# Head of a local-attention and scan kernel: image transposed in quarters, drift products and loads reordered, normalisation in three parts

### Which function is being tuned?

```python
x = x + _L0_conv_ref(_gn(x), Wq, bq, Wk, bk, Wv, bv, Wo, bo)      # x: 16 x 32 x 32 x 96, f32
x = x + _L1_conv_ref(_gn(x), A, Bv, Cv, Dv, res_scale)

def _gn(v, G=32, eps=1e-05):                  # over the image and the 3 channels of a group
    g = v.reshape(B_, H_, W_, G, C_ // G)
    m = jnp.mean(g, axis=(1, 2, 4), keepdims=True)
    s = jnp.var(g, axis=(1, 2, 4), keepdims=True)
    return ((g - m) / jnp.sqrt(s + eps)).reshape(v.shape)

# _L0_conv_ref: attention of each pixel over its 3 x 3 window, 8 heads of 32;
# kv_in holds the 96 channels of the window's pixels and two offsets (dists)
q = jnp.einsum('bxyc,chd->bxyhd', x, Wq) + bq
k = jnp.einsum('bxykc,chd->bxykhd', kv_in, Wk) + bk
v = jnp.einsum('bxykc,chd->bxykhd', kv_in, Wv) + bv
scores = jnp.einsum('bxyhd,bxykhd->bxyhk', q, k) * scale
attn = jax.nn.softmax(scores, axis=-1)
o = jnp.einsum('bxyhk,bxykhd->bxyhd', attn, v)
return jnp.einsum('bxyhd,hdc->bxyc', o, Wo) + bo

# _L1_conv_ref: h_t = h_{t-1} @ A + Bv * x_t, y_t = Cv * h_t + (Dv + res) * x_t,
# along rows, columns and the two diagonals, summed
```

### What does the change do?

The first image is transposed, measured and drained in four quarters of two blocks instead of two halves, with four banks; its group statistics go to `v_ps` instead of `job_ps`, and no longer wait for a drain. `wo` is loaded from ScalarE's queue instead of SyncE's. An exponential of one column is run on ScalarE at the start. The three drift steps stand between pieces of padding ahead of the first keys, and use one bank; the padding is 14 calls' worth instead of 18. Both first key products come before the first queries. Image 0 is normalised in three parts (rows 0 to 5, 5 to 13, 13 to 32), and what reads it waits for the parts that it needs. The second windows are copied in slot 1 instead of 0, and the second pair of values is made in slot 0 instead of 1. Three memsets of GpSimd come before its inverse root instead of after it.

```diff
--- before.py
+++ after.py
@@ -91,8 +91,8 @@
     V_KEYS = KC * max(r1 - r0 for r0, r1 in V_ROWS)
-    WIN_SLOTS = [-1, 0, 3, 7, 8, 10]
-    V_SLOTS = [0, 1, 1, 2, 4, 5, 7, 8, 9, 10, 11, 12]
+    WIN_SLOTS = [-1, 1, 3, 7, 8, 10]
+    V_SLOTS = [0, 0, 1, 2, 4, 5, 7, 8, 9, 10, 11, 12]
     EPS, SCALE = 1e-5, float(depth) ** -0.5
@@ -103,7 +103,8 @@
     PLACES = ("early", "mid", "late", "end")
-    JOBS = {(-1, n): job for n, job in enumerate([("XT", 0, 0), ("XT", 0, 1), ("G1", 0), ("K", 0, 0, 0), ("K", 0, 0, 1)])}
+    XT_JOBS = [4, 2]
+    JOBS = {(-1, n): job for n, job in enumerate([("XT", 0, u) for u in range(XT_JOBS[0])] + [("G1", 0), ("K", 0, 0, 0), ("K", 0, 0, 1)])}
     JOBS |= {(0, "early"): ("K", 0, 1, 0), (0, "mid"): ("K", 0, 1, 1), (1, "mid"): ("K", 0, 2, 0), (2, "early"): ("K", 0, 2, 1),
@@ -162,7 +163,7 @@
         k_bd = sb("k_bd", [P, 2, 2, 2, HP * WP])
-        stats1 = sb("stats1", [C, 2, 6])
+        stats1 = sb("stats1", [C, XT_JOBS[0], 6])
         gn1 = sb("gn1", [C, 4])
@@ -183,6 +184,7 @@
         blank = sb("blank", [P, P])
+        first_exp = sb("first_exp", [P, 1])
         minus_half = sb("minus_half", [C, 1])
@@ -238,10 +240,14 @@
-        NORM_ROWS = [(0, 2 * BR + 1), (2 * BR + 1, H)]
-        BANK_OF = {("XT", 0, 1): score_banks[0], ("K", 0, 0, 1): pt_ps, ("K", 0, 1, 1): scan_ps} | {("K", 1, part, 1): scan_ps for part in range(len(K_ROWS[1]))}
+        NORM_ROWS = [[(0, BR + 1), (BR + 1, 3 * BR + 1), (3 * BR + 1, H)], [(0, 2 * BR + 1), (2 * BR + 1, H)]]
+        def parts_to(i, row):
+            return (len(NORM_ROWS[0]) if i else 0) + next(n + 1 for n, (_, r1) in enumerate(NORM_ROWS[i]) if min(row, H) <= r1)
+        BANK_OF = {("XT", 0, 1): score_banks[0], ("XT", 0, 2): score_banks[1], ("XT", 0, 3): qt_ps, ("G1", 0): v_ps, ("K", 0, 0, 1): pt_ps, ("K", 0, 1, 1): scan_ps} | {("K", 1, part, 1): scan_ps for part in range(len(K_ROWS[1]))}
@@ -407,8 +413,6 @@
             sp.dma_start(pos, ins["rows"][:, heads * depth:]).then_inc(drift_in, 16)
-            for hg in range(2):
-                sp.dma_start(wo[2 * depth * hg:2 * depth * (hg + 1)], ins["wo"].rearrange("(r n) (g c) -> n g r c", r=2, g=2)[:, hg]).then_inc(drift_in, 16)
             sp.dma_start(fixed_in[:, P:], ins["constants"][:, P:]).then_inc(mask_in, 16)
@@ -460,7 +464,7 @@
                 after(pe, ot_ready, s - 3)
-                pe.wait_ge(xp_ready, 2 * i + (1 if n < 2 else 2))
+                pe.wait_ge(xp_ready, parts_to(i, BR * (n + 1)))
                 src = xp_img[i][:, 1 + BR * n:1 + BR * n + BR, 1:W + 1].rearrange("p r (b c) -> p r b c", c=BC)
@@ -539,14 +543,15 @@
                     i, u = job[1:]
-                    for j in range(NJ // 2):
-                        jj = u * (NJ // 2) + j
+                    n = NJ // XT_JOBS[i]
+                    for j in range(n):
+                        jj = u * n + j
                         done = nc.tensor.transpose(bank[0:C, P * j:P * j + P], by_token[:, i, C * jj:C * jj + C], ident)
...
                 else:
-                    done = group_statistics(bank, stats1 if job[0] == "G1" else stats2[:, job[1]])
+                    done = group_statistics(bank, stats1[:, 0:XT_JOBS[job[1]]] if job[0] == "G1" else stats2[:, job[1]])
                 done.then_inc(job_done, 1)
@@ -563,11 +568,11 @@
                 elif job[0] == "G1":
-                    pe.wait_ge(stats1_done, 2 * (i + 1))
+                    pe.wait_ge(stats1_done, sum(XT_JOBS[:i + 1]))
                 elif job[0] == "G2":
...
                 elif job[0] == "K":
-                    pe.wait_ge(xp_ready, 2 * i + 2)
+                    pe.wait_ge(xp_ready, parts_to(i, sum(K_ROWS[i][job[2]]) - 1))
                 run_job(job)
@@ -609,6 +614,22 @@
+            def drift_sources():
+                pe.wait_ge(drift_in, DRIFT_IN)
+                for g in range(2):
+                    done = nc.tensor.transpose(op_ps[:, 2 * g:2 * g + 2], wv_rows[:, P * g:P * g + P], ident[0:2, 0:2])
+                done.then_inc(drift_done, 1)
+            def drift_product():
+                pe.wait_ge(drift_made, 1)
+                for g in range(2):
+                    done = nc.tensor.matmul(op_ps[0:2, P:P + C], wv_pos[:, g, :], wo[:, g, :], start=(g == 0), stop=(g == 1))
+                done.then_inc(drift_done, 1)
+            def drift_lines():
+                pe.wait_ge(drift_made, 2)
+                nc.tensor.matmul(op_ps[0:C, 2 * P:2 * P + W + H], drift[:, :], pos[:, :], start=True, stop=True).then_inc(drift_done, 1)
             def keep_busy(n, bank):
@@ -616,37 +637,31 @@
             pe.wait_ge(blank_zeroed, 1)
-            keep_busy(7, pt_ps)
+            keep_busy(6, pt_ps)
             pe.wait_ge(norm_in, 16)
-            for u in range(2):
-                pe.wait_ge(x_halves[u], 16)
+            for u in range(XT_JOBS[0]):
+                pe.wait_ge(x_halves[2 * u // XT_JOBS[0]], 16)
                 run_job(("XT", 0, u))
-            keep_busy(4, pt_ps)
+            keep_busy(2, pt_ps)
+            pe.wait_ge(members_made, 1)
+            pe.wait_ge(stats1_done, XT_JOBS[0])
+            run_job(("G1", 0))
+            keep_busy(1, pt_ps)
+            drift_sources()
+            keep_busy(2, pt_ps)
+            drift_product()
+            keep_busy(2, pt_ps)
+            drift_lines()
+            keep_busy(1, pt_ps)
             pe.wait_ge(act_drained, drains_to(("XT", 0, 0)))
-            pe.wait_ge(members_made, 1)
-            pe.wait_ge(stats1_done, 2)
-            run_job(("G1", 0))
-            keep_busy(4, pt_ps)
-            pe.wait_ge(drift_in, DRIFT_IN)
-            for g in range(2):
-                done = nc.tensor.transpose((op_ps, qt_ps)[g][:, 0:2], wv_rows[:, P * g:P * g + P], ident[0:2, 0:2])
-            done.then_inc(drift_done, 1)
-            keep_busy(2, pt_ps)
-            pe.wait_ge(drift_made, 1)
-            for g in range(2):
-                done = nc.tensor.matmul(scan_ps[0:2, 0:C], wv_pos[:, g, :], wo[:, g, :], start=(g == 0), stop=(g == 1))
-            done.then_inc(drift_done, 1)
-            keep_busy(1, pt_ps)
             pe.wait_ge(weights_in, 16)
...
             run_job(("K", 0, 0, 0))
+            run_job(("K", 0, 0, 1))
             queries(0)
-            run_job(("K", 0, 0, 1))
-            pe.wait_ge(drift_made, 2)
-            nc.tensor.matmul(op_ps[0:C, 0:W + H], drift[:, :], pos[:, :], start=True, stop=True).then_inc(drift_done, 1)
             for s in range(SLOTS):
@@ -722,7 +737,7 @@
                 r0, r1 = V_ROWS[part]
-                act.wait_ge(xp_ready, 2 * i + 2)
+                act.wait_ge(xp_ready, parts_to(i, r1 - 1))
                 after(act, v_done, V_PAIRS * (g - 1))
@@ -766,9 +781,10 @@
                 if job[0] == "XT":
-                    u = job[2]
-                    dst = x_cm[:, :].rearrange("c (p j) -> c p j", j=NJ)[:, :, u * (NJ // 2):(u + 1) * (NJ // 2)]
-                    src = bank[0:C, :].rearrange("c (j p) -> c p j", p=P)
+                    _, i, u = job
+                    n = NJ // XT_JOBS[i]
+                    dst = x_cm[:, :].rearrange("c (p j) -> c p j", j=NJ)[:, :, u * n:(u + 1) * n]
+                    src = bank[0:C, 0:P * n].rearrange("c (j p) -> c p j", p=P)
                     nc.scalar.activation(dst, src, ACT.Copy).then_inc(act_drained, 1)
@@ -781,7 +797,7 @@
                 if job == ("XT", 1, 0):
-                    act.wait_ge(xp_ready, 2)
+                    act.wait_ge(xp_ready, len(NORM_ROWS[0]))
                     act.wait_ge(res_ready, 1)
@@ -810,6 +826,13 @@
+            def drift_lines():
+                act.wait_ge(scan_in, SCAN_IN)
+                act.wait_ge(drift_done, 3)
+                terms = op_ps[0:C, 2 * P:2 * P + W + H]
+                nc.scalar.activation(lines[:, 0:W], terms[:, 0:W], ACT.Identity, bias=bovec)
+                nc.scalar.activation(lines[:, W:W + H], terms[:, W:W + H], ACT.Copy).then_inc(lines_made, 1)
             def out_copy(i, u):
@@ -818,16 +841,20 @@
             act.dma_start(by_token[:, 0, half], x_v[0][:, half]).then_inc(x_halves[0], 16)
-            act.wait_ge(stats1_done, 1)
-            drain_job(("XT", 0, 0))
-            act.wait_ge(stats1_done, 2)
-            drain_job(("XT", 0, 1))
+            for hg in range(2):
+                act.dma_start(wo[2 * depth * hg:2 * depth * (hg + 1)], ins["wo"].rearrange("(r n) (g c) -> n g r c", r=2, g=2)[:, hg]).then_inc(drift_in, 16)
+            act.wait_ge(blank_zeroed, 1)
+            nc.scalar.activation(first_exp[:, :], blank[:, 0:1], ACT.Exp)
+            for u in range(XT_JOBS[0]):
+                act.wait_ge(stats1_done, u + 1)
+                drain_job(("XT", 0, u))
             act.wait_ge(drift_done, 1)
             for g in range(2):
-                done = nc.scalar.activation(wv_pos[:, g, :], (op_ps, qt_ps)[g][:, 0:2], ACT.Copy)
+                done = nc.scalar.activation(wv_pos[:, g, :], op_ps[:, 2 * g:2 * g + 2], ACT.Copy)
             done.then_inc(drift_made, 1)
```

(26 more changed lines are left out.)

### What did one profiled run look like?

One profiled execution on the slowest core, in us unless ns is written; L12 is line 12 of the kernel. 1 busy time (PEld: TensorE's weight loads), 2 busy tenths in 40 slices (PEclk: granted clock), 3 DMA queues, 4 the chain that ended last, 5 costly groups with the idle time before them and its releaser, 6 DMA issues.

```text
span 112.2 us, 3985 instructions; the slowest of 8 cores (111.4 to 112.2 us)
## 1 busy us (share of the span) xinstructions
PE 103.1 (92%) x1613; PEld 84.0 (75%) x1613; DVE 71.9 (64%) x181; ACT 64.8 (58%) x133; POOL 44.6 (40%) x53
## 2 busy tenths in 40 slices
PE   6989999699999979999989999899988999899970
PEld 6978667488788867868967888576966888679960
DVE  0345562456679678666664858887656878966860
ACT  0072978549745636778467668737454326693951
POOL 7008689702030547320312157230323007568840
PEclk9999999999999999999999999999999999999998
DMA  2754000531530025000530044230300000000033
GB/s 70 179 102 132 0 6 2 141 101 44 147 89 10 3 75 138 4 6 0 132 94 21 21 107 121 63 75 21 90 6 0 9 3 0 0 0 9 0 140 140
DMA packets 10164, 6.45 MB, mean 58 GB/s; under 512 B 1337, under 2 KB 9913, under 8 KB 10146
## 3 DMA queue, kind: packets, MB, share of 16 engines
q1 hardware_dynamic: 10002, 6.00, 20.1%
q10 hardware_dynamic: 144, 0.20, 0.6%
HBM read 1.36 MB, written 0.79 MB: 19 GB/s over the span
## 4 chain that ended last, share of the span: by engine, by line
PE 65%; ACT 8%; DVE 6%; DMA 6%; SPq 5%; issue 5%; DVEq 2%; POOL 1%; ACTq 0%
PE v_ps L478 7%; PE op_ps L502 7%; PE qt_ps L467 6%; DMA v_sb<-v_tok 6%; SPq L426 5%; PE score_ps L457 5%; PE pt_ps L615 5%; PE job_ps L547 5%; PE scan_ps L601 4%; PE pt_ps L489 4%; PE score_ps L601 4%; PE op_ps L526 4%; ACT state L792 3%; PE qt_ps L601 2%; PE scan_ps L547 2%
## 5 line engine op out<-in xcount | busy, mean ns | idle before, releaser
L1139 POOL TENSOR_TENSOR probs<-probs,mx 128x480 f32<-128x480 f32 (+1 forms) x17 | 16.0, 943 | 45.1 <-DVE mx L906 45.0
L900 DVE TENSOR_TENSOR probs<-score_ps,fixed_in 128x480 f32<-128x480 f32 (+1 forms) x17 | 10.6, 624 | 9.4 <-PE score_ps L457 9.4
L748 ACT ACTIVATE v_tok<-v_ps 120x512 f32<-120x512 f32 (+1 forms) x12 | 7.2, 599 | 9.7 <-PE v_ps L478 7.1
L478 PE MATMUL v_ps<-weights,xw 99*120 99x256 f32 (+1 forms) x48 | 12.5, 384 | 0.1
L739 ACT ACTIVATE q_sb<-qt_ps 128x256 f32<-128x256 f32 x16 | 6.2, 386 | 10.4 <-PE qt_ps L467 10.3
L502 PE MATMUL op_ps<-v_sb,pt_sb 128*32 128x66 f32 x480 | 10.1, 223 | 1.6 <-issue 1.0
L502 PEld LDWEIGHTS op_ps<-v_sb,pt_sb 128*32 128x32 f32 x480 | 7.7, 108 | 4.9 <-issue 4.2
L467 PE MATMUL qt_ps<-xp,weights 99*128 99x128 f32 x64 | 11.0, 294 | 0.0
L906 DVE TENSOR_REDUCE mx<-probs 128x8 f32<-128x480 f32 (+1 forms) x17 | 10.6, 622 | 0.5
L734 ACT ACTIVATE probs<-probs 128x480 f32<-128x480 f32 (+1 forms) x17 | 9.8, 577 | 1.8 <-POOL probs L1139 1.8
L457 PE MATMUL score_ps<-k_bd,q_sb 64*32 64x120 f32 x512 | 10.6, 270 | 0.1
(11 more groups left out here) (138 smaller groups left out, 211.6 us busy)
## 6 DMA issues: line engine op xcount, KB each, us to landing
v_sb<-v_tok SPq DMA_DIRECT2D x24, 123.8 KB, 2.6
out<-by_token SPq DMA_DIRECT2D x4, 192.0 KB, 1.9
v_sb<-v_tok SPq DMA_DIRECT2D x8, 82.5 KB
by_token<-in_x SPq DMA_DIRECT2D x1, 384.0 KB, 4.5
v_sb<-v_tok SPq DMA_DIRECT2D x8, 41.2 KB
weights<-in_weights SPq DMA_DIRECT2D x1, 297.0 KB
by_token<-in_x ACTq DMA_DIRECT2D x1, 192.0 KB, 3.0
by_token<-in_x SPq DMA_DIRECT2D x1, 192.0 KB, 3.6
```

What stands on the lines that cost most here:

```text
L478: done = nc.tensor.matmul(dst, xw[:, g % 2, 2 * pair + t, 0:KC * (r1 - r0)], wv.rearrange("c (j e d) -> c e j d", e=2, d=depth), start=Tru ...
L900: nc.vector.tensor_tensor(by_bank(probs[:, s % 2, heads_of(g), 0:NK], g), scores_of(g), by_bank(mask[:, heads_of(g)], g), ALU.add)\
L1139: nc.gpsimd.tensor_tensor(scores, scores, mx[:, s % 2, heads_of(g)].unsqueeze(2).broadcast_to(list(scores.shape)), ALU.subtract)\
```

### What were the times without the change?

| what | value |
|---|---|
| time, median of 3 executions | 113.61 us (113.56 to 114.14) |
| the profiled execution | 113.71 us, span 112.2 us on the slowest core |
| spans of the 8 cores | 111.4 to 112.2 us |
| PE busy | 103.1 us, 92% of the span |
| DVE, ACT, POOL busy | 71.9, 64.8, 44.6 us |
| chain that ended last | PE 65%, ACT 8%, DVE 6%, DMA 6%, SPq 5% |

### Did it help?

Run time went up by 4.5%.

| | before | after |
|---|---|---|
| time, median of 4 executions each | 113.87 us (113.56 to 114.14) | 118.97 us (118.85 to 119.28) |
| ratio, 95% interval | | 1.0451 (1.04 to 1.0503) |
| the profiled execution | 113.71 us | 118.85 us |
| span of its slowest core | 112.2 us | 117.1 us |

The account below looks back on a forecast made before the run. A chain across the engines was taken to bound the first 22 us, TensorE the rest. Terms: 113.6 - 1.0 (head) - 0.8 (wait at the first weighted sum) = 111.8 us, range 111.0 to 113.0.

Parts of the forecast that it names:

- The group statistics start 1.0 us earlier: First link of the head: statistics write another bank, skip ScalarE's drain and begin near 6.3 us instead of 7.29.
- The normalisation begins near 8.4 us: VectorE's normalisation of image 0 in the head: start near 8.4 us instead of 9.41, first, smaller part ending near 8.7.
- TensorE reaches the first keys near 9.6 us: End of the head's chain: first key product near 9.6 us instead of 10.65, counted as 1.0 us saved.
- The 0.96 us wait ahead of the first weighted sum goes: TensorE at 20.76 us: values' second pair comes a slot earlier, so most of the wait goes; 0.8 us counted.
- What the head saves reaches the end almost whole: After the head: later work is a queue on TensorE, not a wait for something fixed in time, so savings carry through.
- The strongest way to end slower: Head: less padding and more gaps keep TensorE slow, doubling roughly 3 us of products; about 114.8 us; slower by over 0.5%: 0.05.

### Why the kernel became slower, and which steps of the forecast held

The main cause: in the new order TensorE asks for the drift sources, two small products that need five loads, at 7.1 to 7.8 us, before the loads are complete (7.5 to 8.9 us over the cores), and stands idle there for 0.25 to 1.9 us. On the four cores that idled 1.0 us or more, its granted clock fell to 0.50, the 1.2 GHz level: at 8.0 to 8.6 us on cores 2, 4 and 7, still in the wait (on core 2 only 0.4 us into it), and near 11 us on core 0, 2 us after the wait. On core 7, the slowest, the stretch from 8 to 10 us has a mean of 0.65 and that from 22 to 24 us one of 0.94, with 0.50 between, so the clock was low for about 13.6 us (1.4 + 12 + 0.24). Core 3 idled 0.32 us there and kept 2.4 GHz. Against it core 7 was 7.1 us late at the scores of the second slot: 1.2 us are the later landing and about 6.0 us the low clock. At the end it was 7.2 us behind (117.1 against 109.9 us).

Two runs show the cause. With the three small loads of the rows issued ahead of the weights and nothing else altered, the changed kernel took 112.68 us, 1.0% less than before, with every core's mean clock at 0.996 or more in the profiled execution. With the same three loads issued last in the kernel before, that kernel took 119.67 us. The first shows that the loss goes when these loads come early, the second that their coming late is enough for it. It isn't the only idle stretch that can do it: with the loads of `wo` put back in their old place, one core lost its clock after a wait of 1.19 us for the second half of the image.

The Trainium skill, "TensorE: Matmul & The Clock Gate", Part 1, says that the array's throttled state is the default and activity releases it, and that in three measured kernels the gate's events were at half and full rate only. The trace agrees: the first padding products took 239 ns each, later ones 124 ns, and the fallen cores show 0.50 and nothing between.

The steps of the forecast, one by one:

- *The group statistics start 1.0 us earlier, near 6.3 us, as they no longer wait for ScalarE's drain.* Held: 6.23 us on core 3 and 6.28 on core 7, from 7.29.
- *The normalisation begins near 8.4 us.* Held: 8.46 us on core 3, from 9.41.
- *TensorE reaches the first keys near 9.6 us, 1.0 us earlier, since about as many drift products and padding stand before them.* This is the step that failed. It counted the instructions ahead of the keys and not what they wait for. In the trace of before the loads were complete at 7.1 to 8.2 us and TensorE asked at 8.6 to 9.2 us, so no row showed a wait; but the margin was only 0.7 to 1.5 us. The new order asks about 1.5 us earlier, which uses it up, and the loads came 0.6 us later on average besides. The waits and the low clock put the keys at 13.3 us on core 7. Even without a wait the term was too large. With the rows loaded first, the keys began 0.4 us earlier than before on average over the cores. On core 3 of that run the statistics began at 6.53 us instead of 7.29, but from there to the keys it took 3.69 us instead of 3.36 (before: core 1).
- *The 0.96 us wait ahead of the first weighted sum goes, for 0.8 us.* Held, and a little more: on core 3 the queries ahead of it run to 20.31 us and the weighted sum starts at that moment. With the rows loaded first, the first weighted sum came 1.4 us earlier on average than before (20.3 against 21.7 us), 1.0 us more than the keys.
- *What the head saves reaches the end almost whole.* Held. In the same run the fifteenth weighted sum also came 1.4 us earlier (83.8 against 85.2 us), and the spans were 110.1 us on average, against 111.8 us before. The time itself fell by 1.3 us where 1.8 had been summed, mainly because the keys gained 0.4 us and not 1.0.
- *The strongest way to end slower: gaps and thin padding leave TensorE at its slow rate in the head, for 114.8 us*, with all ways to end slower given a chance of 0.05. The slow rate was named, but tied to the padding and priced at 3 us of products. It was triggered by a wait for data, and it outlasted the head: 13.6 us at half clock. It was also thought of as one risk per kernel. It strikes core by core, and the slowest sets the time: the changed kernel had four or five slow cores in every execution.

Two rivals fell as main causes. Putting the loads of `wo` back on SyncE's queue left the kernel at 118.91 us, though it did bring image 1's load back behind the rest and had the five loads complete 0.3 us earlier on average. And thinner padding or the new order of keys, queries and values can't be it alone, since the run with the rows first has both. Whether thinner padding makes a core more likely to fall over the same wait is not shown: with the old padding cores kept their clock over 1.47 us and less and fell from 1.57 us on, with the thin padding they fell over 1.01 and 0.68 us but one kept it over 1.27 us. The Trainium skill, "DMA: Bandwidth & Descriptors", section "Issuing engines are not separate DMA queues", says that a second issuing engine saves only issue time, as all feed the same DMA engines. The trace fits: image 1 was issued 1.7 us earlier, and the mask's load took 4.0 to 5.6 us to land over the eight cores instead of 2.4 to 3.9; with `wo` back it took 3.0 to 3.7 us.

Left open: what decides between a fall and none for waits of 0.7 to 1.5 us. In the old kernel with the rows last one core kept its clock over 1.47 us, and with `wo` put back another lost it after 0.68 us. Filling the wait with six more calls of padding gave 113.55 to 114.12 us in half of the executions, no gain, and one core of eight still fell behind in the rest, which no trace explains; three of those five cores show a mean clock of 1.00, so the clock may not be what held them up.

### What carries over to other kernels?

Before moving work earlier, find out when each of its loads lands. A trace without a wait for a load says only that it landed in time for the old order. Here a wait of 1.45 us in the head cost 6 us more through TensorE's clock, and the slowest of eight cores sets the time. Issuing the small loads that are needed early ahead of the large ones gave 112.68 us; padding over the wait gave 113.55 us at best.

### What did the runs show of the hardware?

- Once fallen, the granted clock stayed at 0.50 for 13.6 us on core 7 with TensorE busy in nearly all of it; one idle stretch of 1.45 us cost about 6.0 us. In the old kernel with the rows loaded last it stayed low for 3.4 to 10.2 us, and the longer it did, the longer the core took: 115.0 us after 3.4 us, 117.7 us after 10.2 us.
- The loads of the rows, 0.5 to 1 KB each, issued behind 297 KB of weights, were complete together with those of `wo` 4.2 us after the last issue on core 3 of the changed kernel and 5.4 us on core 7, in the same execution. Nothing in the program differs between those cores.
- The profile shows a granted clock of 1.00 from the start, though the first products took twice the time of later ones (239 against 124 ns); at the start the durations are the better witness.
